# Routed experts behind four attention layers: where rows are scattered, where block tables are made, and how far ahead rows are loaded

**Profile.** One profiled execution on the slowest core, in us unless ns is written; L12 is line 12 of the kernel. 1 busy time (PEld: TensorE's weight loads), 2 busy tenths in 40 slices (PEclk: granted clock), 3 DMA queues, 4 the chain that ended last, 5 costly groups with the idle time before them and its releaser, 6 DMA issues. The chain is left out here.

```text
span 1368.2 us, 22565 instructions
## 1 busy us (share of the span) xinstructions
PE 1032.3 (75%) x7903; PEld 653.5 (48%) x7903; DVE 771.0 (56%) x2293; ACT 517.0 (38%) x1443; POOL 444.4 (32%) x607
## 2 busy tenths in 40 slices
PE   4886888698777879933886878788876879951884
PEld 2553565367444433431653556356543423341884
DVE  6877843882544691353877853683454692262443
ACT  2643653455311006501752563465211105610452
POOL 4006511650312003355005521650231103442774
PEclk9998999998987888955998999998988798965998
DMA  5001000210001000024000100300001000022123
GB/s 195 2 2 26 22 10 8 86 25 2 18 0 62 1 0 1 7 96 171 1 2 16 33 9 1 93 17 10 11 8 62 1 1 1 2 93 75 51 54 118
DMA packets 25154, 47.59 MB, mean 35 GB/s; under 512 B 6205, under 2 KB 16449, under 8 KB 23632
## 3 DMA queue, kind: packets, MB, share of 16 engines
q1 hardware_dynamic: 22768, 41.89, 9.8%
q0 software_dynamic: 2272, 4.24, 1.0%
HBM read 31.72 MB, written 7.38 MB: 29 GB/s over the span
## 5 line engine op out<-in xcount | busy, mean ns | idle before, releaser
L637 PE MATMUL ps<-place,hT 128*128 128x512 f32 x224 | 125.6, 689 | 26.6 <-DVE normal L1349 24.6
L1632 POOL TENSOR_SCALAR small<-mv 128x4 f32<-128x4 f32 x32 | 7.3, 228 | 339.9 <-DVE mv L1228 339.9
L1679 POOL TENSOR_TENSOR rn<-rn,mhalf 128x8 f32<-128x8 f32 x64 | 112.0, 1750 | 5.3
L1034 ACT ACTIVATE probs<-probs,nm 128x77 f32<-128x77 f32 x256 | 88.5, 347 | 60.1 <-DVE nm L1320 59.7
L628 PE MATMUL ps<-cs,probs 128*77 128x128 f32 (+1 forms) x512 | 81.1, 296 | 30.0 <-ACT probs L1062 19.4
L1516 DVE TENSOR_REDUCE region<-ps 128x2 f32<-128x768 f32 (+3 forms) x88 | 92.0, 1121 | 11.8 <-PE ps L913 11.8
L628 PEld LDWEIGHTS ps<-cs,probs 128*77 128x77 f32 (+1 forms) x512 | 66.3, 157 | 57.6 <-ACT probs L1062 24.5
L1183 ACT ACTIVATE probs<-ps 128x1024 f32<-128x1024 f32 (+3 forms) x44 | 28.4, 706 | 141.3 <-PE ps L936 141.3
L637 PEld LDWEIGHTS ps<-place,hT 128*128 128x128 f32 x224 | 43.2, 216 | 79.9 <-DVE normal L1349 44.7
L1528 DVE COPY region<-ps 64x512 f32<-64x512 f32 x32 | 22.0, 688 | 97.4 <-PE ps L949 96.9
L936 PE MATMUL ps<-region 32*128 32x128 f32 (+3 forms) x512 | 74.6, 521 | 2.8 <-DVE region L1518 2.8
(11 more groups left out here) (266 smaller groups left out, 2445.9 us busy)
## 6 DMA issues: line engine op xcount, KB each, us to landing
region<-region SPq DMA_DIRECT2D x56, 130.0 KB, 2.3
place<-weights SPq DMA_DIRECT2D x4, 1668.0 KB, 11.3
region<-down_in SPq DMA_DIRECT2D x2, 2064.0 KB, 7.7
place<-constants SPq DMA_DIRECT2D x2, 2048.0 KB, 7.7
place<-up_in SPq DMA_DIRECT2D x2, 2048.0 KB, 7.9
region<-rows SPq DMA_DIRECT2D x39, 65.0 KB, 1.8
region<-routed SPq DMA_DIRECT2D x8, 256.0 KB, 5.0
wt<-weights SPq DMA_DIRECT2D x2, 640.0 KB, 6.2
```

What stands on the lines that cost most here:

```text
L637: last = nc.tensor.matmul(bank[0:rows, 0:cols], lhsT, rhs, start=(i == 0), stop=(i == len(terms) - 1))
L1034: last = nc.scalar.activation(row, row, ACT.Exp, bias=st.nm[:, i % 2, n:n + 1], accum_out=st.sums_of[:, t % 2, 4 * g + n:4 * g + n + 1])
L1679: g.tensor_tensor(rn, rn, mhalf[:, 0:8], ALU.pow).then_inc(st.norms.sem, 1)
```

**Starting point.**

| | before |
|---|---|
| median of 3 executions | 1364.48 us (1363.26 to 1369.08) |
| the profiled execution | 1369.92 us, span 1368.2 us |
| PE / DVE / ACT / POOL busy | 75% / 56% / 38% / 32% |
| first round begins to load x | 7.42 us |
| second round begins to load x | 624.60 us |
| last issue of a store of x in the second round ends | 1225.84 us |
| first transpose of the blocks to last indirect store | 1260.44 to 1353.96 us |
| L528 Gelu, 128x128, 156 on ACT | 44.5 us, 368 ns each |
| L568 copy of the first matrix, 39 on DVE | 18.2 us, 467 ns each |
| L570 scale and bias, 39 on DVE | 15.7 us, 401 ns each |
| L594 copy of the second matrix, 39 on POOL | 24.1 us, 618 ns each |
| L598 cast of the row numbers, 39 on POOL | 7.4 us, 189 ns each |
| L603 indirect store, 39 on POOL | 38.5 us, 986 ns each |
| L1640 copy in cross attention on POOL | 0.61 us each, idle 16 us between pairs |
| table loads on ACT at the lines of Identity (L1111, L1163, L1169, L1193) | none |
| a table load on ACT at another line | 1.28 us |

**Task.**

```python
x = x + cross_attention(layernorm(x), ctx, mask)          # A
x = x + local_layers(layernorm(x))                        # B
x = x + autocorrelation(layernorm(x), ctx)                # C
# D
nx = layernorm(x, ln1_w, ln1_b)
x1 = causal_attention(nx) 
nx2 = layernorm(x1, ln2_w, ln2_b)
topk_vals, topk_idx = top_k(nx2 @ gate_W, 2)
gate_w = softmax(topk_vals)
for e in range(8):                                        # 512 hidden columns each
    h = gelu(nx2 @ fc1_w[e].T + fc1_b[e])
    y = h @ fc2_w[e].T + fc2_b[e]
    moe_out += y * gates[..., e]                          # gate of e, 0 where e is not chosen
x = x + (x1 + moe_out)
```

**Patch.** It moves work between stages and engines.

- The rows of stream 1 are no longer scattered at the end of their round, but during cross attention of the next round (one indirect DMA in every second of 16 steps), and for the last round at the start of `expert_blocks`. In the first round the slots hold a number out of bounds, so those 8 DMAs write nothing. The rows' buffer moves to a place that stage A leaves alone; GpSimd waits for all 8 before stage B.
- The tables (numbers, experts, starts) are made in every round, right after the last stream's last sum; the padding rows are written in every round, by SyncE, before the round's barrier.
- Rows are loaded ten blocks ahead instead of six. SyncE, VectorE and GpSimd read 13 table entries into registers at once instead of one per block.
- Scale and bias of a block's transposed rows move from VectorE to ScalarE; the cast of row numbers moves from GpSimd to VectorE. GpSimd keeps the copies of the second matrix and the indirect stores.
- The values' and rows' memory is cleared once at the start, on VectorE and GpSimd (4416 columns each).

```diff
-AHEAD = 6
-DOWN_AT = 6144
+AHEAD = 10
+LOADED = 13
+ROWS_AT = 5760
+DOWN_AT = 6944
+TABLES_AT = 7040
...
-        self.rows = part(0, TOP, TILES, ROW)
-        at = TOP * TILES * ROW
+        self.rows = part(ROWS_AT, TOP, TILES, ROW)
+        at = ROWS_AT + TOP * TILES * ROW
...
+                v.memset(streams[0].values_rows, 0.0)
                 for st in streams:
-
-                    for values in (st.vnat, st.vmix):
-                        v.memset(values[:, :, LHEADS * (LHD + 1):], 0.0)
+                    v.memset(st.slots[:], SPARE)
...
+            @block.gpsimd
+            def _(pool):
+                nc.gpsimd.memset(streams[1].values_rows, 0.0)
...
+        def loaded(engine, table, first, n, top):
+
+            registers = [engine.alloc_register(f"{table.name}_{first + i}") for i in range(n)]
+            engine.load(registers, table[0:1, first:first + n])
+            return [engine.snap(r, min_val=0, max_val=top) for r in registers]
+
+        def scatter_rows(st, i, t):
+
+            nc.gpsimd.indirect_dma_start(rows_dram, bass.IndirectOffsetOnAxis(st.slots[:, i, t:t + 1], 0), st.rows[:, i, t, :], None,
+                                         bounds_check=SPARE - 1, oob_is_err=False).then_inc(scattered, 16)
+
+        def block_tables(dve, link):
...
+            v.tensor_scalar(numbers[:], taken[:], -1.0, None, ALU.add).then_inc(tables_ready, 1)
...
+            v.tensor_scalar(starts[:], start, float(SPARE), None, ALU.min).then_inc(tables_ready, 1)
...
-                sp.dma_start(rows_dram[SPARE:SPARE + P, :], nothing[:]).then_inc(padded, 16)
-                sp.wait_ge(pads_ready, 1)
-                for e in range(EXPERTS):
-                    row = nc.sync.value_load(numbers[0:1, e:e + 1], min_val=0, max_val=SPARE - P)
-                    sp.dma_start(rows_dram[bass.ds(row, P), :], nothing[:]).then_inc(padded, 16)
                 sp.dma_start(whole, per_partition(part_dram.rearrange("b n d -> (b n) d"))).then_inc(whole_in, 16)
-                sp.wait_ge(blocks_ready, 2)
-                sp.wait_ge(padded, 16 * (EXPERTS + 1))
+                first_rows = loaded(nc.sync, starts, 0, LOADED, SPARE)
+                sp.wait_ge(scattered, 16 * TOP * TILES)
                 for b in range(BLOCKS):
-                    row = nc.sync.value_load(starts[0:1, b:b + 1], min_val=0, max_val=SPARE)
+                    if b and b % LOADED == 0:
+                        first_rows = loaded(nc.sync, starts, b, LOADED, SPARE)
+                    row = first_rows[b % LOADED]
...
-                for b in range(BLOCKS):
+                for i in range(BLOCKS + 2):
+                    if i < BLOCKS:
+                        act.wait_ge(rows_turned, i + 1)
+                        if i >= 2:
+                            act.wait_ge(hidden_made, i - 1)
+                        nc.scalar.activation(xT[:, i % 2, :], turned[i % 2][:, 0:P], ACT.Identity, bias=w("ln2b"), scale=w("ln2w")
+                                             ).then_inc(inputs_ready, 1)
+                    b = i - 2
+                    if b < 0:
+                        continue
...
-                        e = nc.vector.value_load(experts[0:1, i:i + 1], min_val=0, max_val=EXPERTS - 1)
+                        if i % LOADED == 0:
+                            numbers_of = loaded(nc.vector, experts, i, LOADED, EXPERTS - 1)
+                        e = numbers_of[i % LOADED]
                         if i >= 2:
                             dve.wait_ge(hidden_made, i - 1)
                         v.tensor_copy(w1[:, i % 2, :], up[:, bass.ds(e, 1), :].rearrange("p a n -> p (a n)")).then_inc(up_ready, 1)
-                        dve.wait_ge(rows_turned, i + 1)
-                        v.tensor_scalar(xT[:, i % 2, :], turned[i % 2][:, 0:P], w("ln2w"), w("ln2b"), ALU.mult, ALU.add).then_inc(inputs_ready, 1)
+                        dve.wait_ge(rows_in[i % AHEAD], 16 * (i // AHEAD + 1))
+                        if i >= AHEAD:
+                            dve.wait_ge(results_out[(i - AHEAD) % 3], 16 * ((i - AHEAD) // 3 + 1))
+                        v.tensor_copy(targets[:, i % AHEAD:i % AHEAD + 1], rows[:, i % AHEAD, P + 1:ROW]).then_inc(targets_ready, 1)
                     b = i - 4
                     if 0 <= b < BLOCKS:
                         dve.wait_ge(results_made, b + 1)
+                        dve.wait_ge(targets_ready, b + 1)
...
-                pool.wait_ge(blocks_ready, 2)
+                for t in range(TILES):
+                    for i in range(TOP):
+                        scatter_rows(streams[1], i, t)
                 for i in range(BLOCKS + 4):
                     if i < BLOCKS:
-                        e = nc.gpsimd.value_load(experts[0:1, i:i + 1], min_val=0, max_val=EXPERTS - 1)
+                        if i % LOADED == 0:
+                            numbers_of = loaded(g, experts, i, LOADED, EXPERTS - 1)
                         if i >= 3:
                             pool.wait_ge(results_made, i - 2)
-                        g.tensor_copy(w2[:, i % 3, :], down[:, bass.ds(e, 1), :].rearrange("p a n -> p (a n)")).then_inc(down_ready, 1)
-                        pool.wait_ge(rows_in[i % AHEAD], 16 * (i // AHEAD + 1))
-                        if i >= AHEAD:
-                            pool.wait_ge(results_out[(i - AHEAD) % 3], 16 * ((i - AHEAD) // 3 + 1))
-                        g.tensor_copy(targets[:, i % AHEAD:i % AHEAD + 1], rows[:, i % AHEAD, P + 1:ROW]).then_inc(targets_ready, 1)
+                        g.tensor_copy(w2[:, i % 3, :], down[:, bass.ds(numbers_of[i % LOADED], 1), :].rearrange("p a n -> p (a n)")
+                                      ).then_inc(down_ready, 1)
                     b = i - 4
                     if 0 <= b < BLOCKS:
                         pool.wait_ge(results_ready, b + 1)
-                        pool.wait_ge(targets_ready, b + 1)
                         g.indirect_dma_start(routed_dram, bass.IndirectOffsetOnAxis(targets[:, b % AHEAD:b % AHEAD + 1], 0), result[:, b % 3, :], None,
...
+                        if st.index == STREAMS - 1:
+                            block_tables(dve, link)
...
+                            if last_stage == "D" and st.index == STREAMS - 1 and i < NA and i % 2 == 1:
+                                scatter_rows(st, i // 2 % TOP, i // 4)
                             yield ("A", i)
...
+                        if last_stage == "D":
+                            pool.wait_ge(scattered, 16 * TOP * TILES)
...
-                        pool.wait_ge(*st.row_gates.done("D"))
-                        for t in range(TILES):
-                            for i in range(TOP):
-                                g.indirect_dma_start(rows_dram, bass.IndirectOffsetOnAxis(st.slots[:, i, t:t + 1], 0), st.rows[:, i, t, :], None,
-                                                     bounds_check=SPARE - 1, oob_is_err=False).then_inc(scattered, 16)
-                        if st.index == STREAMS - 1:
+                        if st.index == 0:
+                            pool.wait_ge(*st.row_gates.done("D"))
+                            for t in range(TILES):
+                                for i in range(TOP):
+                                    scatter_rows(st, i, t)
+                        else:
                             pool.wait_ge(scattered, 16 * STREAMS * TOP * TILES)
                             g.tensor_scalar(token[:], token[:], float(STREAMS * SEQ), None, ALU.add)
...
                     if last_stage == "D":
+                        sp.wait_ge(tables_ready, 1)
+                        for row in loaded(nc.sync, numbers, 0, EXPERTS, SPARE - P):
+                            sp.dma_start(rows_dram[bass.ds(row, P), :], nothing[:]).then_inc(padded, 16)
+                    sp.wait_ge(x_out, 16 * STREAMS)
+                    if last_stage == "D":
+                        sp.wait_ge(padded, 16 * (EXPERTS + 1))
+                        sp.wait_ge(tables_ready, 3)
```

More of the change, by code:

```diff
@@ L205, in __init__ @@
         self.vmix = part(kz + qz + vz, TILES, VW)
+        self.values_rows = part(kz + qz, 2 * vz)
         n = LHEADS * (LHD + 1)
@@ L305, in __init__ @@
         self.mask_in = sem("mask_in" + s)
-        self.x_out = sem("x_out" + s)
 REGION = LHEADS * (WIN + SEQ) + PAIRS * SEQ + 2 * TILES * VW
@@ L364, in program @@
         up_in = sem("up_in")
+        x_out = sem("x_out")
         down_in = sem("down_in")
         scattered = sem("scattered")
+        padded, tables_ready = (sem(n) for n in ("padded", "tables_ready"))
         layer_in = [sem(f"layer_in{l}") for l in range(LAYERS)]
@@ L369, in program @@
         causal_in = sem("causal_in")
-        rotary_in = sem("rotary_in")
-        autocorrelation_in = sem("autocorrelation_in")
+        rotary_autocorrelation_in = sem("rotary_autocorrelation_in")
         rotary_made = sem("rotary_made")
@@ L432, in _, with pieces @@
                 v.tensor_copy(nothing[:, P + 1:ROW], c("nowhere"))
+            @block.gpsimd
```

(66 more changed lines are left out.)

**After the run.** The kernel now needs 1.7% less time.

| | before | after |
|---|---|---|
| median | 1366.76 us (4 runs, 1363.26 to 1369.08) | 1345.12 us (4 runs, 1343.17 to 1348.48) |
| ratio | 1 | 0.9831, 95% interval 0.9802 to 0.986 |
| the profiled execution | 1369.92 us, span 1368.2 us | 1343.70 us, span 1342.0 us |
| PE / DVE / ACT / POOL busy | 75% / 56% / 38% / 32% | 77% / 57% / 40% / 34% |
| mean granted clock of PE | 0.871 | 0.876 |

What follows compares the result with a forecast made beforehand. Three stretches not filled by matrix work bound the time: the joint between rounds, the path behind the last round, and the blocks. 8 + 8 + 9.5 - 1.3 - 1.3 - 2 - 1 = 20 us saved: 1344.5 us, range 1337 to 1353.

Steps and rivals of the forecast that it cites:

- the pace: In the expert blocks: rows ten ahead bring 2.25 us per block to 2.0 us, 9 to 10 us saved.
- a table load: Start of the expert blocks: ScalarE's table load now falls between the first blocks, 1.3 us lost.
- register loads: In the expert blocks: loading table entries into registers costs 1 us.
- Joint of the rounds: Between the rounds: GpSimd done about 10 us earlier, SyncE's padding ends near 613 us instead of 620.7; 8 us saved.
- Last joint: Behind the last round: 8 us of padding and tables leave the path, 8 scatters (10 us) enter; 8 us saved.
- Blocks: TensorE waits for rows every second block; ten ahead remove that: 2.0 us per block, 9 to 10 us saved.
- Cross attention: In each round: 8 scatters among its copies delay them by perhaps 1 us, 2 us lost in all.
- Start: At the program's start: the longer clearing costs about 1.3 us.
- The way to the other side: In the blocks: ScalarE loads a table twice per block, 4.1 us blocks, total near 1426 us; chance 2%.

**Why the prediction was right, and where its steps missed.**

The change makes the kernel 1.7% faster (ratio 0.9831, 0.9802 to 0.986; 1345.12 us), because three waits at which TensorE had nothing to do became shorter: the joint between the two rounds by 8.8 us, the joint between the last round and the expert blocks by 9.2 us, and the 39 expert blocks by 7.8 us, in spans of 1368.2 and 1342.0 us. The main cause in the blocks is the number of rows loaded ahead, ten instead of six: alone in the kernel before, it took 14.0 us off them. Against that stand 1.9 us of longer clearing at the start and 0.9 us at the end. The forecast was 1344.5 us, with 8, 8 and 7.2 us for the three (9.5 for the pace, less 1.3 for a table load and 1 for register loads), and 1.3 and 2 us lost elsewhere. The sum holds, but some of its terms do not, and that it comes so close is in part luck: in the blocks the forecast had too little gained by the pace (9.5 us against 14.4) and too little given back (2.3 us against 6.1), and in the last joint it had the right 8 us for a reason that the runs refute.

- **Joint of the rounds: right, a little small.** The forecast had GpSimd done 10 us earlier with 8 scatters instead of 16, and SyncE's padding as the new end, at 1 us each and near 613 us. With all 16 scatters back at the round's end and the rest of the change kept, this joint took 26.34 us instead of 17.60: the split of the scatter is the whole of this gain. The padding did become the end of the round: SyncE waited 2.3 us for it to land, until 613.1 us, about 0.3 us later than GpSimd alone would have ended the round. With the padding moved behind the last barrier the joint was 1.36 us shorter, 1.0 us of it since GpSimd's last scatter then landed sooner. The size of the padding was not the forecast one. It was issued in 3.99 us for eight, where it took 7.97 us before, since the eight row numbers are now read into registers in one go, which saves (7.97 - 3.99) / 7 gaps = 0.57 us per padding; the landing, 2.3 us, was not in the forecast. The read itself is less than half of the 0.57 us, as the reads of the kernel before show (shortest, median and longest in ns):

```profile
L467 SPq TENSOR_LOAD <-numbers x8: 263/268/511, 1245.7 to 1253.6; - x8
```

  The Trainium skill, "DMA: Bandwidth & Descriptors", section "Latency and other measured facts", gives a floor of about 600 ns for a `tensor_load`. This trace does not agree: these reads took 263 ns at the least and 268 ns in the median.
- **Last joint: right size, wrong reason.** The forecast counted 8 us of padding and tables as taken off the path by moving them into the rounds. With both put back behind the barrier the joint took 30.93 us, and not the 40 us or so that 8 us more on the path would give. They then run beside GpSimd's 8 scatters of 10.2 us and are issued 4.6 us before the last of these. With the 8 scatters put back ahead of the barrier instead, and tables and padding left in the rounds, it took 31.02 us. What shortens this joint by 9 us is that scatters and the chain of tables and padding no longer stand one behind the other; either move alone does it. Doing both adds nothing there.
- **Blocks: the mechanism was right, three sizes were not.** The forecast had TensorE wait for rows in every second block, since they were loaded six ahead, and ten ahead remove the wait. Ten ahead, changed alone in the kernel before, brought the blocks from 93.52 to 79.57 us and the kernel to 1351.94 us (ratio 0.9862, 0.9801 to 0.9922). Six ahead in the changed kernel brought them up to 97.96 us and the kernel to 1356.61 us. The pace is then TensorE's own, 1.90 us; the forecast took 2.0, from 2.25 in three blocks where all 38 intervals have 2.28 in the mean: 38 x (2.28 - 1.90) = 14.4 us, not 9.5. That is 14 us gained by one number. The changed kernel keeps only 7.8 of them: its other edits to the blocks give 6 us back. The forecast had 2.3 us for that.
- **What gives the 6 us back.** Take the intervals between the first products of successive blocks, against those of the kernel before with ten ahead. The second and third are longer by (5.15 + 2.41) - (2.33 + 1.90) = 3.3 us, and the two at which 13 registers are loaded by (3.44 - 1.90) + (3.14 - 1.90) = 2.8 us. There VectorE stands still during a read of up to 3.24 us, where a read of one number took 0.30 us and, once per block, held nothing up. No run put the single reads back alone, so the 2.8 us are read from the traces. With scale and bias back on VectorE the blocks took 83.58 instead of 85.73 us, and the kernel 1340.54 us; with Gelu's table loaded ahead of the blocks they took 83.91 us. The forecast's 1.3 us for the table was the right price of the load, and left out what stood around it; its 1 us for register loads was 1.8 us short.
- **The rest of the start is the clock, and that is not settled.** TensorE was at half its clock for the first 9.6 us of the blocks, and before the change for the first 3.8 us. In these rows, of one stretch each, the first after the change and the second before it, the granted clock is the number behind GpSimd's busy time:

```profile
1241.00:1251.00 10.00, 8.42 (x36) 7.55 (x37) 1.69 (x7) 5.18 (x13) 0.62 (x1) 0.51 0.26 60
```

```profile
1260.00:1270.00 10.00, 9.03 (x62) 8.44 (x62) 4.56 (x13) 4.43 (x16) 4.36 (x10) 0.79 0.16 39
```

  A mean of 0.51 over these 10 us is 9.8 us at 0.50, and 0.79 is 4.2 us; 0.2 and 0.4 us of that lie before the first transpose. At 0.50, which is 1.2 GHz, the eight first products of a block take 1.92 us, at 1.00, or 2.4 GHz, 1.06 us with the overlap of the next. TensorE had stood still for 27 us ahead of it in the one and 36 us in the other. That the table load kept the clock down was a theory; with the load in the same place and only tables and padding moved, the clock rose after 3 to 4 us, so the load alone does not decide it. In that kernel the second and third interval took 4.17 and 1.90 us instead of 5.15 and 2.41; by this one pair of profiles about 1.5 of the 3.3 us at the start are the clock's.
- **Cross attention: charged 2 us, none seen.** The forecast charged 2 us for 8 scatters per round among its copies. Cross attention up to the next layer's statistics took 97.76 us in round 1, against 97.73 before, and 100.47 in round 2, against 101.58. With the scatters taken out of it again it took 98.16 and 100.19 us. The timeline of the changed kernel shows the scatters in GpSimd's gaps:

```profile
670.86 0.61 POOL L1675 COPY turned_qk<-rsum 128x512 f32<-128x512 f32 x1 [2.03 <-DVE rsum L1286]
671.62 0.98 POOL L458 DMA_INDIRECT rows<-region,slots  x1 [0.15 <-issue]
672.90 0.97 POOL L458 DMA_INDIRECT rows<-region,slots  x1 [0.30 <-issue]
687.89 0.61 POOL L1675 COPY turned_qk<-rsum 128x512 f32<-128x512 f32 x1 [14.01 <-DVE rsum L1286]
```

  14.01 us of idle time remain in a gap after two scatters.
- **Start: 1.9 us lost, 1.3 forecast.** VectorE's clearing of 4416 columns takes 3.74 us, and the first load of x begins at 9.29 instead of 7.42 us. But the first scatter of round 1 came at 598.22 us in both profiled executions, so that this time stays in the total is not shown.
- **The way to the other side did not happen.** The forecast gave 2% to a kernel 60 us slower, in which ScalarE loads a table twice per block. Identity and Gelu alternate on ScalarE, and the 39 blocks hold one table load. The Trainium skill, "ScalarE: Activation LUTs", section "Table sets: the hidden batching unit", says that cheap functions such as identity are in every table set; the trace agrees, with one load of 1.28 us and none at the line of Identity.

**What to carry to other kernels.**

Where two chains meet at a barrier, ask which of them overlap afterwards: moving either one of two serial pieces may give the whole gain, and moving both gives it once. Where a ring of buffers sets the pace, count its cycle (when a buffer is released, plus the load's time) against the number of buffers before moving work between engines: here one number gave 14 us, and the moves beside it cost 6. Work reads cheap when it is spread over blocks and dear when it is bunched: 13 register reads at once stalled the pipeline by 1.2 to 1.5 us, one per block not at all; at a joint, where nothing hid eight single reads, the bunching saved 4 us of issuing.

**What the runs showed of the hardware that had not been expected.**

- TensorE's clock at the start of the same 39 blocks rose between 3 and 10 us after the first transpose, in eight kernels with nearly the same start. With all 16 scatters at the round's end it was at 1.00 after 4 us, fell back to 0.50 at 7 us and was at 1.00 again after 11.
- Eight direct DMAs beside eight indirect ones made the last indirect one land later: GpSimd waited 2.42 us for it in the middle joint, and 1.40 us with the direct ones moved behind the barrier. At the end of round 2 it waited 3.12 us.
- A scatter whose slots are all out of bounds costs GpSimd as much as a real one: it spends about 1 us on each in the first round too, where the 8 in cross attention write nothing.
- VectorE's read of 13 numbers into registers took up to 3.24 us and a read of one 0.30 us: per number, reading them together was hardly cheaper there, and all of it came at once.
